# Expert weights split in pieces by due tables, a four-slot token buffer with gates and token numbers in sixteen blocks, and TensorE's transposes of the activation ahead of the products with the low part of x

**Trace summary.** One profiled execution on the slowest core, in us unless ns is written; L12 is line 12 of the kernel. 1 busy time (PEld: TensorE's weight loads), 2 busy tenths in 40 slices (PEclk: granted clock), 3 DMA queues, 4 the chain that ended last, 5 costly groups with the idle time before them and its releaser, 6 DMA issues.

```text
span 791.6 us, 21273 instructions
## 1 busy us (share of the span) xinstructions
PE 717.7 (91%) x3655; PEld 583.4 (74%) x3656; DVE 579.1 (73%) x1464; ACT 436.4 (55%) x1021; POOL 369.0 (47%) x294
## 2 busy tenths in 40 slices
PE   7999999987588999999999999999999999999994
PEld 5565555556477878887888888888888888888883
DVE  4588888875556777778778777777877778777782
ACT  1765555651134555566555565656656566555652
POOL 1007777777673344444443443444334443444443
PEclk9999999997579999999999999999999999999998
DMA  8987776677797999999999999999999999999975
GB/s 299 365 288 267 288 289 237 228 293 250 269 283 149 217 240 212 228 212 223 208 213 203 206 206 217 223 239 216 218 206 252 211 214 212 239 197 214 179 103 73
DMA packets 174395, 179.73 MB, mean 227 GB/s; under 512 B 36865, under 2 KB 128769, under 8 KB 174369
## 3 DMA queue, kind: packets, MB, share of 16 engines
q0 software_dynamic: 30976, 73.48, 42.5%
q1 hardware_dynamic: 119248, 68.09, 33.4%
q10 hardware_dynamic: 24144, 37.89, 15.2%
HBM read 92.25 MB, written 87.13 MB: 227 GB/s over the span
## 4 chain that ended last, share of the span: by engine, by line
PE 64%; issue 11%; POOL 9%; ACT 4%; DMA 4%; DVE 3%; DVEq 2%; ACTq 1%; SPq 1%; POOLq 0%
PE bank L1228 12%; PE bank L1229 11%; PE bank L1232 10%; POOL x_sorted L420 9%; PE bank L1205 5%; PE bank L1206 4%; PE bank L1207 4%; PE bank L1209 4%; PE bank L1208 4%; DMA x_sorted<-xn_kept,slots 2%; PE bank L1060 2%; PE bank L1188 2%; PE bank L1189 2%; ACT w_hi L525 2%; PE bank L1084 1%
## 5 line engine op out<-in xcount | busy, mean ns | idle before, releaser
L465 POOL DMA_INDIRECT out_dram<-ctx_all,tile_token x144 | 234.0, 1625 | 318.8 <-ACT ctx_all L624 160.8
L1228 PE MATMUL bank<-w_hi,xT_hi 128*128 x576 | 201.9, 351 | 22.6 <-issue 16.6
L1229 PE MATMUL bank<-w_lo,xT_hi 128*128 x576 | 195.7, 340 | 0.0
L420 POOL DMA_INDIRECT x_sorted<-xn_kept,slots x112 | 116.0, 1036 | 90.0 <-issue 88.5
L1228 PEld LDWEIGHTS bank<-w_hi,xT_hi 128*128 128x128 f32 x576 | 108.9, 189 | 53.3 <-issue 50.3
L632 ACT ACTIVATE probT<-bank 128x192 f32<-128x192 f32 x144 | 47.3, 329 | 164.9 <-PE bank L1232 154.1
L1232 PE MATMUL bank<-w_hi,xT_lo 128*128 x576 | 124.3, 337 | 0.0
L611 ACT ACTIVATE xT_hi<-x_all 128x512 fp32r<-128x512 f32 x146 | 91.6, 627 | 44.4 <-DVE x_all L961 44.0
L961 DVE STREAM_TRANSPOSE x_all<-x_all 128x512 f32<-128x512 f32 x146 | 103.9, 711 | 14.6 <-DMA x_all<-x_sorted 10.1
L1229 PEld LDWEIGHTS bank<-w_lo,xT_hi 128*128 128x128 f32 x576 | 109.1, 189 | 2.7
L1232 PEld LDWEIGHTS bank<-w_hi,xT_lo 128*128 128x128 f32 x576 | 103.1, 190 | 0.0
(11 more groups left out here) (198 smaller groups left out, 1108.8 us busy)
## 6 DMA issues: line engine op xcount, KB each, us to landing
x_all<-x_sorted SPq DMA_DIRECT2D x584, 64.0 KB
w_raw<-in_w_gate_up_dram ACTq DMA_DIRECT2D x28, 768.0 KB
w_raw<-in_w_down_dram ACTq DMA_DIRECT2D x28, 512.0 KB
x_sorted<-pad_rows SPq DMA_DIRECT2D x1, 8720.0 KB, 32.3
x_all<-in_x_dram SPq DMA_DIRECT2D x8, 512.0 KB, 4.8
ctx_all<-in_ctx_dram SPq DMA_DIRECT2D x8, 512.0 KB, 6.7
out_dram<-x_all SPq DMA_DIRECT2D x8, 512.0 KB, 6.0
w_raw<-in_w_gate_up_dram SPq DMA_DIRECT2D x4, 768.0 KB
```

The lines of the kernel that those rows point to most:

```text
L420: pool.indirect_dma_start(out=x_sorted, out_offset=bass.IndirectOffsetOnAxis(ap=to[:, u, k:k + 1], axis=0), in_=rows[:, u, :], in_offset=N ...
L465: pool.indirect_dma_start(out=out, out_offset=bass.IndirectOffsetOnAxis(ap=tile_token[:, k:k + 1], axis=0), in_=y_sb[:, i, :], in_offset=N ...
L1228: pe.matmul(out_gu, xT_hi[:, s, c * P:(c + 1) * P], gate_up(w_hi, c), start=(c == 0), stop=False)
L1229: pe.matmul(out_gu, xT_hi[:, s, c * P:(c + 1) * P], gate_up(w_lo, c), start=False, stop=False)
```

**Old kernel.**

- three runs, median (lowest to highest): 795.19 us (792.14 to 797.13)
- the profiled execution: device time, span of its instructions: 793.31 us, 791.6 us
- busy: PE, PEld, DVE, ACT, POOL: 91%, 74%, 73%, 55%, 47%
- DMA moved: 179.73 MB, 227 GB/s over the span
- chain that ended last: PE 64%, issue 11%, POOL 9%, ACT 4%, DMA 4%, DVE 3%

**Computes.**

```python
router_logits = xt @ gate_w.T                       # xt: 2048 x 512
routing_weights = jax.nn.softmax(router_logits, axis=-1)
top_w, top_idx = jax.lax.top_k(routing_weights, 8)  # then divided by their sum
...
g = jax.nn.silu(jnp.einsum('th,ehi->eti', xt, w_gate))   # 512 -> 192
u = jnp.einsum('th,ehi->eti', xt, w_up)
y = jnp.einsum('eti,eih->eth', g * u, w_down)            # 192 -> 512
out = jnp.einsum('eth,te->th', y, full_w)
```

**Patch.**

**Weights.** Gate and up have tiles of their own (`gu_raw`, `gu_hi`, `gu_lo`, four pieces of 768 columns, two for each expert), down has its own (`down_*`, two experts of 1,024 columns), with a semaphore for each. Tables made on DVE tell for each tile how many pieces are due: with `t` as the tile's number within its expert o, gate-and-up pieces up to `2*o + clip(t, 1, 3) + 1`, down parts up to `o + (t >= 1) + (t >= 4)`. So of expert o+1 the first piece is made at t = 2 and the second at t = 3, and the down weights of o at t = 1 (or at t = 4 of the expert before). ACT follows the table one tile ahead of DVE. ACT makes the high parts, and issues the loads, ahead of `evac_y`. Raw gate and up of expert o+2 are loaded at t = 0, raw down of o+2 at t = 2.

**Tokens.** `xg` has 4 slots, each loaded again as soon as the tile 4 before is transposed (`xT_ready`). `xw` has 16 blocks, and POOL takes the token numbers from there; `tile_token`, its copy L992 and its wait are gone. All table values of a tile are packed in one number, so that each engine loads one register per tile. ACT and DVE loop over quarters of 4 tiles, POOL over 16.

**PE.** The two transposes of tile j-1 stand between the 8 products with `xT_hi` and the 4 with `xT_lo`.

```diff
-        xg = x_all[:, 0:SLOTS, :]
+        xg = x_all[:, 0:4, :]
...
-        w_hi = sb("w_hi", [P, 2, WCOLS], F32R)
+        gu_hi = sb("gu_hi", [P, 4, GH], F32R)
+        down_hi = sb("down_hi", [P, 2, DN], F32R)
...
@@ SP, load_tile
-                    sp.wait_ge(S["act_ready"], SLOTS * (eight + n - 1) + i + 1)
+                if not is_before(eight, k, 4):
+                    sp.wait_ge(S["xT_ready"], SLOTS * eight + k - 3)
...
@@ ACT, ffn
                 xT_hi_part(j + 2, s)
-                if not is_before(eight, k, 1):
+                if not tile_is_before(q, k, 1):
                     split_act_hi(j - 1, o)
-                if not is_before(eight, k, 2):
-                    evac_y(j - 2, (k - 2) % 4, None if is_before(eight, k, 6) else 16 * quarter(eight, k - 6) + 16)
-
-                if not is_before(eight, k, RAW_AFTER):
-                    load_coming_raw(split_reg[(k - RAW_AFTER) % 4])
-                if not is_before(eight, k, 1):
-                    e, h = split_at(act_e, split_reg[(k - 1) % 4])
-                    with act_e.If(e > 0):
-                        split_down_hi(e, h)
-                e, h = split_at(act_e, split_reg[k % 4])
-                with act_e.If(e > 0):
-                    split_gate_up_hi(e, h)
+                split_gu_hi(read_bits(act_e, gu_due_reg, due_reg, 13, 0, 2 * E))
+                split_down_hi(read_bits(act_e, down_due_reg, due_reg, 7, 63, E), j)
+                load_coming_gu(read_bits(act_e, gu_raw_due_reg, due_reg, 0, 1, 1))
+                load_coming_down(read_bits(act_e, down_raw_due_reg, due_reg, 1, 63, E))
+                if not tile_is_before(q, k, 2):
+                    evac_y(j - 2, (k - 2) % 4, None if tile_is_before(q, k, 6) else 16 * (q + (k - 6) // 4 + 1))
...
@@ DVE, ffn
-                if not is_before(eight, k, SLOTS):
-                    dve.wait_ge(added[k % 4], 16 * (quarter(eight, k) - 1))
-                dve.tensor_copy(tile_token[:, k:k + 1], xw[:, k, E:E + 1].bitcast(I32))
+                split_gu_lo(read_bits(dve, gu_due_reg, due_reg, 11, 0, 2 * E))
+                split_down_lo(read_bits(dve, down_due_reg, due_reg, 5, 63, E))
...
@@ PE, ffn
-                pe.reg_load([found_reg, half_reg[i]], tile_needs[0:1, bass.ds(j, 1), :].rearrange("p a b -> p (a b)"))
+                pe.reg_load(found_reg, experts_in[0:1, bass.ds(j, 1)])
                 pe.reg_alu(experts_reg[i], found_reg, 1, ALU.max)
+                pe.reg_alu(half_reg[i], experts_reg[i], 1, ALU.add)
+                pe.reg_alu(half_reg[i], half_reg[i], 1, ALU.bitwise_and)
+                pe.reg_alu(gu_need_reg, experts_reg[i], 2, ALU.mult)
...
+                if not is_before(eight, k, 1):
+                    transpose_act(j - 1, o)
                 pe.wait_ge(S["xT_lo_ready"], begun)
...
                 m.then_inc(S["gu_done"], 1)
-                if not is_before(eight, k, 1):
-                    transpose_act(j - 1, o)
```

More of the change, by code:

```diff
@@ L264, in run_tiles, with run_quarters @@
             return turns
+        def run_quarters(eng, step):
+            turns = load_turns(eng)
+            for k in range(SLOTS):
+                step(k // 4, k % 4)
+            with eng.Fori(2, NT // 4) as q:
+                with eng.If(q < turns):
+                    for k in range(4):
+                        step(q, k)
         def quarter(eight, k):
@@ L272, in is_before, with tile_is_before @@
             return type(eight) is int and SLOTS * eight + k < first
+        def tile_is_before(q, k, first):
+            return type(q) is int and 4 * q + k < first
         def load_turns(eng):
@@ new lines, in split_down_hi @@
+            def split_down_hi(down_due, j):
+                done = act_e.snap(down_done_reg, min_val=2, max_val=E)
+                with act_e.If(done < down_due):
+                    wait_apart(act_e, "act_passed", (S["down_raw_loaded"], 16 * done + 16), (S["y_done"], j - 1))
+                    h = act_e.snap(done & 1, min_val=0, max_val=1)
+                    act_e.activation(down_hi[:, bass.ds(h, 1), :], down_raw[:, bass.ds(h, 1), :], ACT.Copy).then_inc(S["down_hi_ready"], 1)
+                    act_e.reg_alu(down_done_reg, down_done_reg, 1, ALU.add)
@@ L952, in _ @@
[L952 to L961 removed]
+            dve.tensor_scalar(experts_in[:], owner, float(E - 1), 1.0, ALU.min, ALU.add).then_inc(S["rows_ready"], 1)
@@ new lines, in _, with block_of, transpose_x @@
+            dve.scalar_tensor_tensor(act_due[:, 0:NTX - 1], gu_due[:, 1:NTX], 128.0, raw_due[:, 0:NTX - 1], ALU.mult, ALU.add).then_inc(S["tables_ready"], 1)
+            def block_of(q, i):
+                return 4 * (q % 4) + i if type(q) is int else 4 * dve.snap(q & 3, min_val=0, max_val=3) + i
+            def transpose_x(q, k):
+                n, i = divmod(k, 4)
+                if not tile_is_before(q, k, 2):
+                    dve.wait_ge(S["xT_lo_ready"], 4 * q + k - 1)
+                dve.wait_ge(xg_loaded[i], 16 * LOADS * (q + n + 1))
+                dve.transpose(xb[:, i % 2, :].rearrange("p (c b t) -> p b c t", c=HC, b=HC),
+                              xg[:, i, :]).then_inc(S["xT_ready"], 1)
@@ L965, in xT_lo_part, with split_gu_lo, split_down_lo @@
                 dve.tensor_tensor(xT_lo[:, s, :], xb[:, s, :], xT_hi[:, s, :].bitcast(F32), ALU.subtract).then_inc(S["xT_lo_ready"], 1)
-            split_reg = split_registers(dve)
-            expert_reg = dve.alloc_register("expert")
+            due_reg, expert_reg, gu_due_reg, down_due_reg, gu_done_reg, down_done_reg = (
+                dve.alloc_register(n) for n in ("due", "expert", "gu_due", "down_due", "gu_split", "down_split"))
+            def split_gu_lo(gu_due, level=0):
+                done = dve.snap(gu_done_reg, min_val=4, max_val=2 * E)
+                with dve.If(done < gu_due):
+                    wait_apart(dve, "dve_passed", (S["gu_hi_ready"], done + 1))
+                    piece = dve.snap(done & 3, min_val=0, max_val=3)
+                    dve.tensor_tensor(gu_lo[:, bass.ds(piece, 1), :], gu_raw[:, bass.ds(piece, 1), :],
+                                      gu_hi[:, bass.ds(piece, 1), :].bitcast(F32), ALU.subtract).then_inc(S["gu_ready"], 1)
+                    dve.reg_alu(gu_done_reg, gu_done_reg, 1, ALU.add)
+                    if not level:
+                        split_gu_lo(gu_due, 1)
+            def split_down_lo(down_due):
+                done = dve.snap(down_done_reg, min_val=2, max_val=E)
+                with dve.If(done < down_due):
+                    wait_apart(dve, "dve_passed", (S["down_hi_ready"], done + 1))
+                    h = dve.snap(done & 1, min_val=0, max_val=1)
+                    dve.tensor_tensor(down_lo[:, bass.ds(h, 1), :], down_raw[:, bass.ds(h, 1), :],
+                                      down_hi[:, bass.ds(h, 1), :].bitcast(F32), ALU.subtract).then_inc(S["down_ready"], 1)
+                    dve.reg_alu(down_done_reg, down_done_reg, 1, ALU.add)
             def split_act_lo(j, o):
```

283 lines of the change are left out of this document (146 added, 137 removed).

**After the run.** The edit saved 3.0% of the run time.

| | before | after |
| --- | --- | --- |
| median of 10 runs | 793.76 us (791.18 to 797.13) | 769.8 us (768.36 to 773.24) |
| ratio, 95% interval | | 0.9701 (0.9677 to 0.9724) |
| span of the profiled execution | 791.6 us | 768.7 us |
| step per tile, tile 10 to 143 | 3.839 us | 3.683 us |
| one-value reads of PE, DVE, ACT, median | (two, three, two values) 539, 1102, 495 ns | 312, 305, 286 ns |

A forecast was written before the change was run, and what follows sets the result against it. The prediction took late activation low parts, exposing PE's register loads, to bound the expert stage, then PE and transfers side by side: 133 x (3.839 - 3.56) = 37.1, plus 3 at the start, 40 us gained, so 755 us, range 743 to 777.

The forecast's parts named there:

- PE's idle time follows from a late low part: Expert stage: late activation low part exposes PE's register load before the next tile; stage loses 48.6 us against PE's pace.
- The splits on DVE: DVE's step with a 768-column piece is 3.03 us, with down weights 3.33, both under PE's 3.474; at most one part a tile.
- Nothing then reaches PE late through DVE: Expert stage: with DVE's steps under 3.474 us and at most one part a tile, DVE never makes PE late.
- The splits on ACT: ACT: a piece takes 0.85 us, DVE's 34.2 us of waiting nearly goes, the later output copy costs nothing until some 3 us late.
- Registers: Table reads: one value each saves PE about 0.25 us, added operations cost some 0.1; taken as nothing, at most 9 us.
- Transposes: PE: activation transposes moved earlier save no PE time and are covered; loss bounded at about 0.3 us an expert.
- Token buffer: Token slots fall from 8 tiles to 4: 10.0 us needed of 13.9, covered by 3.9 us.
- First tiles: Start of the stage: no weight piece is due in front of the first gate product; gain 3 us, between 0 and 5.
- DMA engines: Transfers: the same bytes in less time bound the step at about 3.55 us; 3.56 taken, between 3.474 and about 3.70.
- the rival on transfers: Expert stage: DMA transfers hold the step at 3.70 us, 774 us in all; chance 0.27.
- the output copy for adds, by more than 15 us: Sign of transfers as the bound: ACT's output copy waits for adds more than 15 us.
- The sum: Whole kernel: 133 x (3.839 - 3.56) = 37.1 us plus 3 at the start, 40 us gained, giving 755 us.

The follow-up runs named there:

- e3: Changed kernel with ACT's output copy ahead of its weight pieces and four branches again: 782.75 us, ratio 0.9883.
- e10: Changed kernel with table reads fetching as many registers as the old one (DVE three, ACT and PE two, extras unused): 797.0 us, ratio 1.0027.
- e2: Changed kernel with the activation's transposes back behind the products with the low part of x: 767.14 us, ratio 0.9708.
- e4: Changed kernel loading only two of four gate/up chunks from the fifth expert on, to relieve the DMA engines: 765.97 us, ratio 0.9662.
- e7: Changed kernel with both gate/up pieces of an expert split in one tile, still 768 columns each: 771.83 us, ratio 0.9714.
- e9: Changed kernel with DVE's token copy (16-column table) and its wait for the add of tile j-8 back: 767.76 us, ratio 0.9659.
- e8: Old kernel with only ACT's output copy moved behind its branches, weight loads and pieces: 793.6 us, ratio 0.9961.
- e11: Old kernel with ACT's output copy last, gates and tokens in 16 blocks, and no token copy or its wait: 797.86 us, ratio 1.0045.

**Why the prediction was right or wrong.**

**That PE's idle time follows from a late low part, with the read exposed behind it: right.** e3 makes more tiles late and loses 13 us, e10 makes the read longer and loses 27. After runs 78 of 133 steps at the 3.47 us that the earlier trace rows gave.

**The splits on DVE: right in kind, and too much was built on it.** DVE's 34.2 us of waiting for ACT did go, and PE loses 3 us ahead of the down products where it lost 17. The kernels with pieces of 768 columns and the read in after's place (after, e2, e3, e4, e7, e9, e10) lose 3 to 7 us there, those with whole pieces (before, e8, e11) 15 to 18. That fits the step, but no run undoes the cut by itself, so that it is the cut is not shown. Two claims of the step failed. "Nothing then reaches PE late through DVE" was taken as nothing late at all: 26 of 132 tiles still are, and the gate product L1067, forecast never more than 3.6 us apart, is more than that apart in 67 of 133 steps, at most 6.40 us. And that at most one part falls in a tile does not matter: with both pieces in one, e7, the time stays.

**The splits on ACT: the piece's cost right (0.84 us forecast 0.85), the copy's place wrong.** That "its price is nothing" is right for the copy. What the step left out is what the old place would cost the silu once four branches stand behind the copy: they and the load's issue hold up whatever comes next in ACT's program. e3 prices it at 13 us with everything else changed, and e8 at nothing without it.

**Registers: wrong.** "I take it as nothing, at most 63 x 0.15 = 9 us where stalls stay." e10 measures 27 us for the reads of all three engines. Two things were missed: DVE's and ACT's reads were not costed at all, only PE's 0.25 us; and in e10 more tiles are late, 36 for 26. The register operations that replace PE's second value were put at 0.1 us and measure 0.24.

**Transposes: right** (e2). **Token buffer: right**, DVE waits for landings 2.0 us in two places of the stage, and e9 puts the removed copy at nothing. **First tiles: right**, 2.8 us for the forecast 3: tile 10's gate and up end at 262.6 instead of 265.4 us.

**DMA engines: mis-sized, and for a reason that was not there.** The step was taken at 3.56 us between 3.474 and 3.70 by a bound on transfers, and measured 3.683. Of its 0.21 us over PE's pace e4 leaves about 0.03 a tile (4 us in 133 tiles) to the waits for adds. By the table of places, 17 of the stage's 29 us lie where the read comes in the open. The result lies nearest the rival on transfers in time, 774 us, but not in cause. In the prediction's own list, "the output copy for adds, by more than 15 us" came true with 16.2 and spoke for that rival; e4 takes these waits away and the time stays.

**The sum.** Idle time before the first and the down products was to be under 15 us; it is 32. The term that is too large, and the step that failed, is the step of 3.56 us, whose 0.09 us above PE's pace were all meant for the transfers and none for late tiles: 133 x (3.839 - 3.56) = 37.1, against 133 x (3.839 - 3.683) = 20.7 us measured; with 2.8 us at the start that is the 24 us of the result.

Undone one at a time, reads and order give back 27 and 13 us, more than the change brought. On the kernel before, the order alone and the order with the tokens bring nothing. So the parts are not a sum, and parts of the change seem to cost time that others win back: the three register operations more on PE, the branches on ACT. Three things stay open: which engine's read carries the 27 us, whether short reads alone would help the kernel before, and whether the cut in pieces is needed, as whole pieces were never tried in the changed kernel nor half pieces in the old one. The loops over quarters were not undone either.

**What to carry to other kernels.**

Where an engine's sequencer reads registers between a wait and the next product, count every register, and on every engine of the loop: 0.2 us each is mostly hidden as long as nothing is late and is paid as soon as something is. Put branches, weight loads and their issue in front of the work that has a tile of cover, not in front of what the next engine waits for. And test parts by undoing them from the finished kernel and by adding them to the old one: here the two disagree, for the order above all. Look also at where an undone part loses its time: e10 is as slow as the kernel before, and in another place.

**What the hardware showed that was not expected.**

Registers that no instruction uses cost the kernel 27 us of 770, at 0.22 to 0.24 us a register in the median reads of e10 against after; a single read can take 1 us more than its median (1.80 us for DVE's three). ACT's loop of four tiles seems to lie close to the size from which its code is fetched anew: two more branches a tile, with their register operations, bring the instruction queue from 22 to 189 packets, waits of up to 9.4 us for the sequencer, and 273 us in all.
